# Two graph networks in one program: what runs on either side of the joint between them

## The edit

Network 0's last body no longer computes VectorE's final statistics of group 0 and GpSimd's power of them; both move into network 1's prologue (`first_statistics`, `first_power`). The prologue's low parts of x now come ahead of `last_statistics` on VectorE, and `first_mean` comes after the statistics and the first maxima. ScalarE's normalising of group 0 moves behind the first exponentials. The last of the six weight matrices is split in three chunks, each with its own semaphore count, in place of one pass over the whole.

```diff
--- before.py
+++ after.py
@@ -118,6 +118,7 @@
         self.sem = sem
         self.ST, self.MV, self.MV2 = sb("st", [P, GT, 6]), sb("mv", [P, GT, 2]), sb("mv2", [P, GT, 2])
         self.WS, self.SD, self.FC, self.half = (sb(name, [P, GT]) for name in ("ws", "sd", "fc", "half"))
+        self.ST2, self.VE, self.next_w_chunk = sb("st2", [P, GT, 6]), sb("ve", [P, GT]), sem("next_w_chunk")
         self.RS0, self.NB0 = sb("rs0", [P, GT]), sb("nb0", [P, GT])
         self.next_x_in, self.next_a_in = sem("next_x_in"), sem("next_a_in")
         self.stored = [sem(f"stored{g}") for g in range(PAIR)]
@@ -174,7 +175,7 @@
         PR = [sb(f"p{s}", [P, GT, P], F32R) for s in range(2)]
         half, mhalf = core.half, sb("mhalf", [P, GT])
         ST, MV, MV2, WS, SD, FC = core.ST, core.MV, core.MV2, core.WS, core.SD, core.FC
-        ST2, VE = sb("st2", [P, GT, 6]), sb("ve", [P, GT])
+        ST2, VE = core.ST2, core.VE
         RS, NB = [core.RS0, sb("rs1", [P, GT])], [core.NB0, sb("nb1", [P, GT])]
         scratch, scratch2 = sb("scratch", [P, 8]), sb("scratch2", [P, 4, GT])
 
@@ -424,7 +425,11 @@
                 last_use = ("N", l, 1, (m + 1) * KC - 1) if m < LIN else ("H", l, 1, GT - 1)
                 act.wait_ge(bank_full, jobs.done(last_use, STEPS - 1))
                 act.wait_ge(core.next_w_in[i], 16)
-                act.activation(W[l][m][0][:, :, :], raw[(i + 2) % RAW][:, :, :], ACT.Copy).then_inc(core.next_w_hi, 1)
+                if i == len(core.next_mats) - 1:
+                    for c in range(KC):
+                        act.activation(W[l][m][0][:, c, :], raw[(i + 2) % RAW][:, c, :], ACT.Copy).then_inc(core.next_w_chunk, 1)
+                else:
+                    act.activation(W[l][m][0][:, :, :], raw[(i + 2) % RAW][:, :, :], ACT.Copy).then_inc(core.next_w_hi, 1)
 
             def split_x(it, g, c):
 
@@ -625,10 +630,9 @@
                         final_deviation(it - 1, 1)
                     if k == 0:
                         masks(it, 1)
-                    if k == INST - 1:
+                    if k == INST - 1 and not last:
                         final_deviation(it, 0)
-                        if not last:
-                            masks(it + 1, 0)
+                        masks(it + 1, 0)
                     if last and k == PAIR:
                         next_weight(0)
                         next_weight(1)
@@ -653,7 +657,14 @@
                 dve.tensor_tensor(W[l][kind][1][:, k, :], stage[m][:, k], as_f32(W[l][kind][0][:, k, :]), ALU.subtract).then_inc(w_lo, 1)
 
             def next_weight(i):
+
                 _, l, m = core.next_mats[i]
+                if i == len(core.next_mats) - 1:
+                    for c in range(KC):
+                        dve.wait_ge(core.next_w_chunk, c + 1)
+                        dve.tensor_tensor(W[l][m][1][:, c, :], raw[(i + 2) % RAW][:, c, :],
+                                          as_f32(W[l][m][0][:, c, :]), ALU.subtract)
+                    return
                 dve.wait_ge(core.next_w_hi, i + 1)
                 dve.tensor_tensor(W[l][m][1][:, :, :], raw[(i + 2) % RAW][:, :, :],
                                   as_f32(W[l][m][0][:, :, :]), ALU.subtract)
@@ -840,7 +851,6 @@
                     add_bias(it, l, g, 2)
                     if last and k == INST - 1:
                         add_bias(it, l, g, 3, LEAD)
-                        final_statistics(it, before[0], before[2], ended)
                         next_weight(5)
                     else:
                         if ended:
@@ -849,7 +859,7 @@
                     if none_before:
                         for c in range(KC):
                             split_weight(HEAD_MATS + 2, c)
-                assert count[0] == V_STEPS, (count[0], V_STEPS)
+                assert last or count[0] == V_STEPS, (count[0], V_STEPS)
 
             for m in range(HEAD_MATS):
                 for c in range(KC):
@@ -860,7 +870,7 @@
             body(STEPS - 1, last=True)
 
     LAST, LAST_C = (LAYERS - 1, PAIR - 1), ("C", LAYERS - 1, PAIR - 1)
-    f_done = sem("f_done")
+    f_done, s_done = sem("f_done"), sem("s_done")
 
     def first_store(sp):
 
@@ -873,6 +883,21 @@
         for t in range(GT):
             ins = act.activation(O[0][:, t, :], O[0][:, t, :], ACT.Identity, bias=NB[0][:, t:t + 1], scale=RS[0][:, t:t + 1])
         ins.then_inc(o_out, 1)
+
+    def first_statistics(dve):
+
+        for t in range(GT):
+            dve.bn_stats(ST2[:, t, :], O[0][:, t, :]).then_inc(s_done, 1)
+        dve.wait_ge(s_done, GT)
+        for t in range(GT):
+            dve.bn_aggr(MV2[:, t, :], ST2[:, t, :]).then_inc(s_done, 1)
+        dve.wait_ge(s_done, 2 * GT)
+        dve.tensor_scalar(VE[:, :], MV2[:, :, 1], 1e-5, None, ALU.add).then_inc(var2_ready, 1)
+
+    def first_power(pool, exponent):
+
+        pool.wait_ge(var2_ready, GROUPS - 1)
+        pool.tensor_tensor(RS[0][:, :], VE[:, :], exponent[:, :], ALU.pow).then_inc(rs_ready, 1)
 
     def first_mean(dve):
 
@@ -919,7 +944,7 @@
         dve.wait_ge(f_done, done + 2 + GT)
 
     spare = [bank[i] for i in range(RING) if i not in [jobs.bank_of[(*LAST_C, t)] for t in range(GT)]] + [ubank[0]]
-    return spare, first_store, first_normalise, first_mean, last_power, last_statistics, last_scale
+    return spare, first_store, first_normalise, first_mean, first_statistics, first_power, last_power, last_statistics, last_scale
 
 
 def network1(nc, core, carried_over, x, adj_t, b_upper, b_self, b_lower, ln_w, ln_b, out):
@@ -957,7 +982,7 @@
         def sem(name):
             return ctx.enter_context(nc.semaphore("n1_" + name))
 
-        spare, first_store, first_normalise, first_mean, last_power, last_statistics, last_scale = carried_over
+        spare, first_store, first_normalise, first_mean, first_statistics, first_power, last_power, last_statistics, last_scale = carried_over
         ident, W, X, O, A, bank = core.ident, core.W, core.X, core.O, core.A, core.bank
         identr = sb("identr", [P, P], F32R)
         bias = sb("bias", [P, LAYERS, 3, D])
@@ -1293,9 +1318,9 @@
                         normalise(it, 0)
 
             split_x(0, 0, first=True)
-            first_normalise(act)
             copy_hlo(0, 0, 0)
             exps(0, 0, 0)
+            first_normalise(act)
             body(0, first=True)
             with act.Fori(1, STEPS - 1, 1) as it:
                 body(it)
@@ -1385,6 +1410,7 @@
 
             masks(0, 0)
             last_power(pool)
+            first_power(pool, mhalf)
             diagonal(0, 0, 0)
             body(0, first=True)
             with pool.Fori(1, STEPS - 1, 1) as it:
@@ -1620,14 +1646,15 @@
                         final_statistics(it, before, pg, ended, range(2, GT))
                 assert count[0] == V_STEPS, (count[0], V_STEPS)
 
-            first_mean(dve)
-            last_statistics(dve, (0, 1), 0)
             for c in range(KC):
                 dve.wait_ge(ht_hi, c + 1)
                 dve.tensor_tensor(HT[0][:, 1, c, :], spare[c][:, :], as_f32(HT[0][:, 0, c, :]), ALU.subtract).then_inc(xt_lo, 1)
+            last_statistics(dve, (0, 1), 0)
             last_statistics(dve, (2, 3), 6)
             dve.memset(scratch[:, 0:1], 0.0).then_inc(drained, CREDIT + jobs.ahead)
+            first_statistics(dve)
             maxima(0, 0, 0)
+            first_mean(dve)
             last_scale(dve, 11)
             carried = {}
             residual(0, -1, 1, range(GT), carried)
```

## What the kernel has to compute

```python
x = _layernorm(x + L0_gnn(x, adj, ...), axis=-1)   # network 0
x = _layernorm(x + L1_gnn(x, adj, ...), axis=-1)   # network 1
# _layernorm: (x - mean) / sqrt(var + 1e-5)
# one layer of network 1:
u = h @ h.T / sqrt(384); a = softmax(u); delta = a * adj
attn = delta / (sum(delta) + 1e-10)
hl, hs, hr = h @ wl.T + bl, h @ ws.T + bs, h @ wr.T + br
ctx = (attn * upper) @ hl + diag(attn) * hs + (attn * lower) @ hr
h = relu((ctx - mean) / sqrt(var + 1e-12) * g + beta)
```

## Where the time went without the edit

| what | value |
|---|---|
| median of 3 runs | 1702.68 us (1702.52 to 1704.36) |
| profiled execution | 1704.43 us |
| span of its trace | 1702.5 us |
| TensorE matmul busy | 1668.2 us (98%) |
| VectorE / ScalarE / GpSimd busy | 1356.1 (80%) / 731.3 (43%) / 954.2 us (56%) |
| barrier left, first instruction of network 1 | 832.74 us |
| first combine of network 1 (matmul of line 1145) starts | 864.71 us |
| transposes of the exponentials (line 1125) start | 848.81 us; the last exponential's accumulator is read by 845.59 us |
| granted TensorE clock, 828 to 830 / 834 to 838 / 842 to 844 / 846 to 850 us | 0.61 / 1.00 / 0.50 / 1.00 |

### One profiled run, no edit

How to read it: one execution, slowest core, us unless ns; L and a number is a source line. 1 busy time by engine, 2 the same in 40 slices (tenths; PEclk the granted TensorE clock), 3 DMA queues, 4 the chain that set the end, 5 groups by cost and what they waited for, 6 DMA issues and landing times.

```text
span 1702.5 us, 31075 instructions
## 1 busy us (share of the span) xinstructions
PE 1668.2 (98%) x9566; PEld 1573.5 (92%) x9566; DVE 1356.1 (80%) x3109; ACT 731.3 (43%) x1657; POOL 954.2 (56%) x965
## 2 busy tenths in 40 slices
PE   9999999999999999999799999999999999999995
PEld 7889988989989888989799999999999999999995
DVE  5777787777777777777878888988888888888877
ACT  4343343334334343344344454444454454454543
POOL 5364454546445354445465756657566665656654
PEclk9999999999999999999899999999999999999998
DMA  7222322222321322323421130311404014140201
GB/s 229 78 81 81 97 83 77 77 80 80 99 77 59 99 80 80 95 89 86 121 66 20 57 63 19 85 13 55 62 29 84 4 55 62 37 80 0 69 7 38
DMA packets 210311, 117.11 MB, mean 69 GB/s; under 512 B 156496, under 2 KB 204112, under 8 KB 210256
## 3 DMA queue, kind: packets, MB, share of 16 engines
q1 hardware_dynamic: 193360, 110.13, 25.0%
q10 hardware_dynamic: 16896, 6.29, 1.7%
HBM read 78.64 MB, written 37.75 MB: 68 GB/s over the span
## 4 chain that ended last, share of the span: by engine, by line
PE 32%; DVE 7%; issue 5%; POOL 4%; ACT 2%; DVEq 0%; POOLq 0%; ACTq 0%
PE core_bank L1133 22%; PE core_bank L1145 6%; POOL n_hl L1338 2%; DVE core_o L1511 2%; PE core_u L1105 2%; PE core_bank L1091 1%; DVE n_hb L1462 1%; DVE core_o L1488 1%; DVE core_o L1523 1%; POOL n_ht L1332 1%; ACT n_hs L1229 1%; PE core_u L1125 1%; DVE n_hs L1462 1%; PE core_u L1114 1%; DVE core_o L1538 1%
## 5 line engine op out<-in xcount | busy, mean ns | idle before, releaser
L1133 PE MATMUL core_bank<-core_w,n_ht 128*128 128x384 f32 x3456 | 617.7, 338 | 0.0
L1133 PEld LDWEIGHTS core_bank<-core_w,n_ht 128*128 128x128 f32 x3456 | 598.8, 188 | 0.0
L355 PE MATMUL core_bank<-n_ht,core_w 128*128 128x512 f32 x1728 | 420.0, 398 | 4.0 <-DVE core_w L653 2.4
L355 PEld LDWEIGHTS core_bank<-n_ht,core_w 128*128 128x128 f32 x1728 | 323.9, 189 | 84.1 <-DVE n_ht L698 6.6
L1338 POOL TENSOR_TENSOR n_hl<-n_hb,n_hl 128x384 fp32r<-128x384 f32 x256 | 271.4, 1081 | 71.4 <-ACT n_hl L1250 71.4
L596 POOL TENSOR_TENSOR n_hl<-n_hb,n_hl 128x384 fp32r<-128x384 f32 x128 | 119.5, 944 | 260.6 <-ACT n_hl L462 260.6
L1250 ACT ACTIVATE n_hl<-n_hb 128x384 fp32r<-128x384 f32 x256 | 128.3, 521 | 201.9 <-DVE n_hb L1462 200.2
L378 PE MATMUL core_bank<-core_w,n_ht 128*128 128x384 f32 x1152 | 210.9, 337 | 0.0
L378 PEld LDWEIGHTS core_bank<-core_w,n_ht 128*128 128x128 f32 x1152 | 200.1, 188 | 2.8
L446 ACT ACTIVATE n_n<-core_bank 128x512 fp32r<-128x512 f32 x192 | 112.9, 593 | 198.5 <-PE core_bank L355 198.5
L703 DVE TENSOR_TENSOR n_n<-core_bank,n_n 128x512 fp32r<-128x512 f32 x192 | 124.5, 686 | 76.7 <-ACT n_n L446 71.2
(11 more groups left out here) (149 smaller groups left out, 2287.6 us busy)
## 6 DMA issues: line engine op xcount, KB each, us to landing
n_f<-in_x_t SPq DMA_DIRECT2D x48, 256.0 KB, 3.0
core_x<-in_x SPq DMA_DIRECT2D x16, 768.0 KB, 4.5
mid<-core_o SPq DMA_DIRECT2D x64, 192.0 KB, 1.9
x<-core_o SPq DMA_DIRECT2D x16, 768.0 KB, 3.7
core_x<-x SPq DMA_DIRECT2D x16, 768.0 KB, 4.5
n_xb<-x SPq DMA_DIRECT2D x60, 192.0 KB, 5.0
out<-core_o SPq DMA_DIRECT2D x15, 768.0 KB, 3.6
n_staging<-mid SPq DMA_DIRECT2D x32, 192.0 KB, 3.9
```

The costliest lines, as they stand in the source:

```text
L355: last = pe.matmul(ps[:, :], lhsT=W[l][side][a][:, k, c * P:(c + 1) * P], rhs=HT[g][b][:, k, :], start=(k == 0 and j == 0), stop=(k == KC ...
L1133: last = pe.matmul(ps[:, 0:D], lhsT=HT[g][:, a, c, t * P:(t + 1) * P], rhs=W[l][m][b][:, c, :], start=(c == 0 and j == 0), stop=(c == KC - ...
```

## Timing with the edit

New time over old: 1.0113, so slower.

The changed kernel takes 1722.44 us (median of 4 runs, 1720.34 to 1724.94) against 1703.09 us before: ratio 1.0113, 95% interval 1.0094 to 1.0132. That is 19 us slower, where 2.2 us less was forecast. The profiled execution took 1720.34 us, its span is 1718.6 us, 16.1 us longer than before.

What follows compares the result with a forecast made beforehand. TensorE was taken to bound the kernel nearly everywhere; 0.4 us at the barrier and 2.0 us at the score parts, with clipping and clock, were taken as 2.2 us off 1702.5 us: 1700.5 us, between 1699.0 and 1702.5.

Steps and rivals of the forecast that it cites:

- the change acts only at the joint of the two networks, once: Where network 0 meets network 1: only TensorE's idle time there was to shrink, 2.2 us in sum.
- The barrier between the networks: End of network 0: TensorE finishes last instead of GpSimd's power, so the barrier comes about 0.4 us sooner.
- The score parts of network 1: Network 1's start: with VectorE's low parts first, score parts start 2.0 us sooner, 2.4 us with the barrier.
- ScalarE's last high part: Network 1's start: taken as there at 835.31, before VectorE's last low part at about 836.0.
- The clock: Network 1's start, open term: up to 2.5 us more if it stays at 2.4 GHz, about 1 us lost if not.
- VectorE's longer queue: Network 1's prologue: statistics add some 2.7 us ahead of the maxima; gain much above 2.4 us is clipped.
- The residual: VectorE in network 1, ended at 849.65 before: to end only some 0.6 us later.
- the 3.0 us of slack: Between the probabilities' low parts and network 1's first combine: to shrink to about 2.4 us.
- The way to slower that was named: Network 1: TensorE waits for exponentials and combines' operands at half clock, about 1704.0 us; chance of slower 0.05.

## Looking back

### Why the prediction was wrong

**What decided the time was not in it.** The prediction said that the change acts only at the joint of the two networks, once, and put its effect on the loops behind it at nothing. That is the step that failed. It missed that a change of VectorE's instruction count ahead of a loop moves that loop in the instruction stream. Network 1's loop on VectorE has 369 instructions, and they come in blocks of 128. In the kernel before it is held whole, and no instruction packet comes from 1060 to 1580 us. The change puts it one instruction later (8 out of network 0's last body, 9 into network 1's prologue). With that its last instruction, the jump back, is the first of a fourth block. Then at each of the five jumps back VectorE stands for 4.05 to 4.19 us, where it was 0.42 to 0.46 us, and five packets of 8 KB come in each step, two or three of them while it stands (51 in all instead of 26). The trace does not say what a packet holds; this is read as the start of the loop being fetched anew. TensorE, which waits for VectorE's drained banks and split values, takes 18.5 us more for these five steps. This is the main cause, and it was shown from both sides: the changed kernel with one VectorE memset handed to GpSimd took 1702.89 us (ratio 1.0005, 0.9996 to 1.0014), and the kernel before with one idle memset more took 1722.93 us (ratio 1.0127). With the last matrix split whole again, two VectorE instructions fewer, the changed kernel took 1702.69 us.

It is the place that matters, not the amount: with 100 memsets more the kernel before stalled about 3 us a jump (1714.51 us), with 127 more it ran at 1703.45 us without a stall, with 255 more without a stall as well. Counted in VectorE instructions ahead of the loop against the kernel before, six places were seen: -1, 0, +127 and +255 free, +1 and +100 not. The Trainium skill, Runtime: NRT & Kernel Launch, section Instruction fetch mechanics, says that a taken branch whose target lies outside the small window of held instructions forces a fetch before execution can go on; the gaps at the jumps and the packets in them agree. It gives 512 held instructions for such an engine, refilled in blocks of 256 (16 KiB). Here the packets are 8 KB (0.21 MB in 26) and the gaps in a straight run of memsets come every 128 instructions, and the measurement decides. How many instructions stay held was not settled. All six places agree with three blocks of 128, and, as an estimate from that page, with two of 256 as well. If four blocks of 128 stayed held over a jump, 369 instructions would be held at any place, and the stall at +1 excludes that.

**The barrier between the networks, 0.4 us sooner: right.** From network 0's last scores to network 1's first instruction it was 15.37 us before and 15.02 us after. The times of the joint below count from those last scores where nothing else is said, as that point itself moves by about a microsecond from run to run.

**The score parts of network 1, 2.0 us sooner on top, 2.4 us together: too much.** From those last scores they start at 20.77 us before and 19.65 us after, 1.1 us sooner in all. Here the step that failed took ScalarE's last high part as fixed against network 1's start. It starts 1.91 us behind VectorE's first memset of network 1 before (832.80 to 834.71 us in the trace) and 3.09 us behind it after (831.32 to 834.41 us), because TensorE's transposes ran at half clock: 1.97 and 1.06 us instead of 1.10 and 0.60 us.

**The clock: open, as said, and it went both ways.** In the traces' own time, it was at half (1.2 GHz) before from 828.4 to 831.8 us, while network 0 ended, and again from 838.7 to 845.5 us. After, it was at half for one longer stretch, from 828.3 to 835.1 us, and at the full 2.4 GHz from then on, so that transposes were slower and score parts (1.67 instead of 2.46 us) and the first 27 projections (5.04 instead of 6.12 us) faster. With the one memset moved to GpSimd it fell again for 3.4 us in those projections, so this part differs from trace to trace.

**VectorE's longer queue: the kind of limit was right, its size was not.** The residual was to end 0.6 us later; it ended 1.3 us later (32.28 us before, 33.58 us after), as the low parts of x, now ahead of it, ended at 19.50 us, where 2.4 us less than the 20.62 us of before was forecast, so 18.2 us. The probabilities' low parts, on which the first combine waits, ended 1.4 us later in turn (44.36 and 45.72 us). So the 3.0 us of slack shrank to 1.6 us and not to 2.4 us, and this set what the joint gave: the first combine started 1.6 us sooner (47.34 and 45.78 us), after a wait of 0.38 us for those low parts. Without the chunks it waited 0.56 us for them and started 1.8 us sooner. Not in the sum was a wait of 1.11 us of the first projections: the memset that frees the banks stands behind both passes of the carried-over statistics, which now come after the low parts.

**What the joint was worth: 1.5 us, not 2.2 us, in the changed kernel's trace** (the second transposes of network 1's exponentials start at 53.89 us before and 52.37 us after); 0.8 us with the memset on GpSimd, where the clock fell again and the first combine did not wait for the low parts, and 1.8 us without the chunks, by the same measure. In the times even that cannot be seen: with the fetch stalls away both kernels stand at the kernel before, 1.0005 and 1.0001, and both intervals exclude the forecast 0.9987. In their traces the rest of network 1 after the second transposes was longer, 833.2 and 832.4 us against 831.2 us, in pieces of about 0.3 us in some steps without a wait that the trace names. With 127 and with 255 memsets in the kernel before it was 831.2 us both times, so the 1 to 2 us seem to go with the change. Why is open.

**The way to slower that was named was not this one.** It was VectorE's longer queue together with a slow clock, with 1704 us. The range ended at 1702.5 us, 20 us below the measured time, because every term in it came from the joint.

### What to carry to other kernels

When an edit changes how many instructions an engine has ahead of a loop, compare the loop's steps before and after first, and the count of instruction packets; if an unchanged loop got slower only at its jumps back, take one instruction away ahead of the loop on the engine that stands still there and measure again, before judging the edit. A loop body that barely fits into what an engine holds is a risk for every later change. Here the kernel was brought back by one instruction less. A few idle instructions ahead of the loop would not have done it: against the kernel before, 1 and 100 more stalled, 127 and 255 more ran free.

An engine's gain at a joint is to be followed through everything that feeds it, at the clock that it will then have: here a part of the forecast gain went because the transposes at the head of that chain ran at half clock, and the high parts, the low parts and the residual behind them each came 0.7 to 1.3 us later than forecast.

### What the runs showed of the hardware

VectorE's instructions are fetched in packets of 8 KB, and a straight run of short ones has a gap of 0.33 us every 128 of them. A loop of 369 instructions was held over its jump back where it lay in three such blocks and not where it lay in four. A jump back whose target is no longer held cost VectorE 3.0 to 4.2 us against 0.4 to 0.5 us otherwise, and the step about five packets. An instruction that also sums its row takes a second record (DVE_READ_ACCUMULATOR). Memsets of one column follow one another every 22 ns (100 in 2.21 us). Times of the changed kernel fell into two groups, 1720.3 and 1724.5 to 1724.9 us, two runs each; nothing here explains the two.
